# An expert layer and a low-rank layer: one rounding, the fetches and the keeping of the second layer, and two low parts moved

### What is the reference?

```python
# x (128, 128, 512), cond_8 (128, 8), 8 experts, H = 1024
expert = argmax(cond_8, axis=-1)
up   = x @ W_up[expert].T + b_up[expert]
gate = x @ W_gate[expert].T + b_gate[expert]
x = x + (silu(up) * gate) @ W_down[expert].T + b_down[expert]
h = einsum('btc,erc->bter', x, As)            # rank 16
lora = einsum('bter,eor,be->bto', h, Bs, cond_8)
x = x + x @ W_base.T + b_base + lora * 2.0
```

### What does the change do?

T3 of the next tile is rounded in the slice of j = 7 instead of in place 9. The fetch of the second layer's half 1 is issued before the raw weights of j = 6's turn instead of j = 7's, and both halves come in three parts instead of two, each with its own semaphore. In the lead, the keeping of the layer is issued behind the raw weights of its turn and spread over two turns, and the wait for it stands only ahead of T4's split. The last plain block is fetched into a free part of `w_hi` and `w_lo` instead of `y_hi` and `y_lo`, together with the others. The low parts of y's blocks B11 and B21 are taken in slice 3.

```diff
@@ -55,7 +55,7 @@
 
 
 L_A11, L_S1, L_A12, L_S2, L_S3, L_S4, L_A22 = (QW * k for k in range(7))
-L_EARLY = 4 * QW
+L_PARTS = ((L_A11, L_A12), (L_A12, L_S3), (L_S3, 7 * QW))
 L_ROW = 7 * QW
 SLICES = (0, 1, 2, 3, None, 4, 5, 6, 7, None)
 LAYER_AT = (4, 9)
@@ -182,7 +182,7 @@
         routing, onehot_ok, ranks_ok, places_ok = sem("routing"), sem("onehot_ok"), sem("ranks_ok"), sem("places_ok")
         numbers_ok, slots_ok, experts_ok, table_ok = sem("numbers_ok"), sem("slots_ok"), sem("experts_ok"), sem("table_ok")
         l_sum, l_hi_ok, l_ok, l_out = sem("l_sum"), sem("l_hi_ok"), sem("l_ok"), sem("l_out")
-        lw_in, plain_in = [sem("lw_in0"), sem("lw_in1")], sem("plain_in")
+        lw_in, plain_in = [sem(f"lw_in{part}") for part in range(len(L_PARTS))], sem("plain_in")
         w_in = [sem("w_in0"), sem("w_in1")]
         x_in = sem("x_in")
         s_in, s1_ok, s2_ok, s4_ok = sem("s_in"), sem("s1_ok"), sem("s2_ok"), sem("s4_ok")
@@ -287,9 +287,9 @@
 
         def plain_block(hi, m, c):
 
-            x_rows, y_rows = (x_hi, y_hi) if hi else (x_lo, y_lo)
+            x_rows, w_rows = (x_hi, w_hi) if hi else (x_lo, w_lo)
             row = {(0, 0): x_rows[:, X_T2, :], (0, 1): x_rows[:, X_T3, :], (1, 0): x_rows[:, X_T4, :],
-                   (1, 1): y_rows[:, X_T2, :]}[m // 2, c // 2]
+                   (1, 1): w_rows[:, 0, W_PLAIN:W_PLAIN + D]}[m // 2, c // 2]
             at = (m % 2) * QW + (c % 2) * P
             return row[:, at:at + P]
 
@@ -378,13 +378,14 @@
                 for u in range(n):
                     sp.dma_start(out[b[u]], o_sb[:, u, :, :].rearrange("p d s -> p (d s)")).then_inc(stored[u], 16)
 
-            def keep_layer():
+            def keep_layer(half, rows):
 
                 sp.wait_ge(l_ok, 9)
-                for half, rows in enumerate((y_hi, y_lo)):
-                    for m in range(2):
-                        sp.dma_start(layer[m, half].rearrange("p (o q) -> p o q", o=NX),
-                                     rows[:, :, m * QW:(m + 1) * QW].bitcast(F32)).then_inc(l_out, 16)
+                for m in range(2):
+                    sp.dma_start(layer[m, half].rearrange("p (o q) -> p o q", o=NX),
+                                 rows[:, :, m * QW:(m + 1) * QW].bitcast(F32)).then_inc(l_out, 16)
+
+            def keep_a21():
                 for half, rows in enumerate((x_hi, x_lo)):
                     sp.dma_start(a21[half], rows[:, X_T4, :].bitcast(F32)).then_inc(l_out, 16)
 
@@ -393,18 +394,17 @@
                 sp.wait_ge(prod1_ok, NR * k + LAYER_AT[m])
                 sp.wait_ge(l_out, 96)
                 slot = LAYER_AT[m] % RING
-                for part, at in enumerate((slice(0, L_EARLY), slice(L_EARLY, L_ROW))):
+                for part, (first, end) in enumerate(L_PARTS):
+                    at = slice(first, end)
                     sp.dma_start(w_hi[:, slot, at].bitcast(F32), layer[m, 0, :, at]).then_inc(lw_in[part], 16)
                     sp.dma_start(w_lo[:, slot, at].bitcast(F32), layer[m, 1, :, at]).then_inc(lw_in[part], 16)
 
-            def load_plain_layer(half, x_rows):
+            def load_plain_layer(half, x_rows, w_rows):
                 for q, at in ((X_T2, L_A11), (X_T3, L_A12)):
                     sp.dma_start(x_rows[:, q, :].rearrange("p (m q) -> p m q", m=2).bitcast(F32),
                                  layer[:, half, :, at:at + QW].rearrange("m p q -> p m q")).then_inc(plain_in, 16)
                 sp.dma_start(x_rows[:, X_T4, :].bitcast(F32), a21[half]).then_inc(plain_in, 16)
-
-            def load_plain_last(half, y_rows):
-                sp.dma_start(y_rows[:, X_T2, :].rearrange("p (m q) -> p m q", m=2).bitcast(F32),
+                sp.dma_start(w_rows[:, 0, W_PLAIN:W_PLAIN + D].rearrange("p (m q) -> p m q", m=2).bitcast(F32),
                              layer[:, half, :, L_A22:L_ROW].rearrange("m p q -> p m q")).then_inc(plain_in, 16)
 
             def raw_free(t, j):
@@ -421,12 +421,15 @@
                     raw_free(0, j)
                     if j == 2:
                         load_x(1, ahead)
-                    if j == 5:
-                        keep_layer()
                     if k < NJ:
                         load_plain(here, k)
                     else:
                         load_blocks(after, k % NJ, sums_after)
+                    if j == 5:
+                        keep_layer(0, y_hi)
+                    if j == 6:
+                        keep_layer(1, y_lo)
+                        keep_a21()
 
             def whole(k, first, tail):
                 t = k + 1
@@ -448,26 +451,23 @@
                         sp.wait_ge(a_f_ok, k + 1)
                         sp.wait_ge(table_ok, 1)
                         load_x(t + 1, ahead)
-                    if j == NJ - 1:
+                    if j == NJ - 2:
                         load_layer(k, 1)
+                    if tail and j == NJ - 1:
+
+                        sp.wait_ge(prod1_ok, last_slice)
+                        sp.wait_ge(table_ok, 1)
+                        load_plain_layer(0, x_hi, w_hi)
+                        load_plain_layer(1, x_lo, w_lo)
                     raw_free(t, j)
                     if plain:
                         load_plain(after, m % NJ)
                     else:
                         load_blocks(here if m < NJ else after, m % NJ, sums_here if m < NJ else sums_after)
-                if tail:
-
-                    sp.wait_ge(prod1_ok, last_slice)
-                    sp.wait_ge(table_ok, 1)
-                    load_plain_layer(0, x_hi)
-                    load_plain_layer(1, x_lo)
                 sp.wait_ge(gate2_ok, last_slice)
                 sp.wait_ge(table_ok, 1)
                 sp.wait_ge(o_ok, drained)
                 sp.wait_ge(table_ok, 1)
-                if tail:
-                    load_plain_last(0, y_hi)
-                    load_plain_last(1, y_lo)
                 store(G, back)
 
             def tile(t, n, back):
@@ -709,6 +709,7 @@
                         y_there(X_T1)
                         blocks(gate_ps, i % RING, L_S1, y_hi, y_lo, X_T1, True)
                         pe.wait_ge(silu_ok, NJ * t + SLICES[i - 1] + 1)
+                        pe.wait_ge(lw_in[1], 32 * (2 * k + m + 1))
                         y_there(X_B21)
                         blocks(other, i % RING, L_A12, y_hi, y_lo, X_B21, True)
                         pe.wait_ge(one_ok, r + 1)
@@ -719,7 +720,7 @@
                         low_rank(other, R_B + m * P, 0).then_inc(prod2_ok, 1)
                         downs(range(lo_n, behind))
                         pe.wait_ge(half_ok, r + 1)
-                        pe.wait_ge(lw_in[1], 32 * (2 * k + m + 1))
+                        pe.wait_ge(lw_in[2], 32 * (2 * k + m + 1))
                         y_there(X_T3)
                         blocks(chain, i % RING, L_S3, y_hi, y_lo, X_T3, False).then_inc(chain7_ok, 1)
                         downs(range(behind, hi_n))
@@ -902,9 +903,6 @@
 
             def whole(k, first, tail):
                 t = k + 1
-                if first:
-
-                    act.wait_ge(l_out, 96)
                 for i, j in enumerate(SLICES):
                     r = NR * k + i
                     chain = chain_ps[i % 2]
@@ -921,6 +919,8 @@
                     if i == 0 and first:
                         split_hid(k, G, NJ - 1)
                         split_block(t, X_B22)
+
+                        act.wait_ge(l_out, 96)
                         split_block(t, X_T4)
                     if i == 3:
                         for q in (X_T3, X_T1, X_T2, X_T4):
@@ -959,7 +959,6 @@
                         if i == NR - 1 and tail:
                             split_x(t + 1, G, 2)
                         elif i == NR - 1:
-                            split_block(t + 1, X_T3)
                             split_block(t + 1, X_B22)
                             split_block(t + 1, X_T4)
                         if layer_m == 0:
@@ -972,6 +971,8 @@
                     act.wait_ge(up2_ok, r + 1)
                     nc.scalar.activation(silu[:, j % 2, HALF:N], up2[:, :], ACT.Silu,
                                          bias=w_bias[:, j, 0:1]).then_inc(silu2_ok, 1)
+                    if j == NJ - 1 and not tail:
+                        split_block(t + 1, X_T3)
                     act.wait_ge(up_ok, NJ * t + j + 1)
                     nc.scalar.activation(silu[:, j % 2, 0:HALF], chain[:, 0:HALF], ACT.Silu,
                                          bias=w_bias[:, j, 0:1]).then_inc(silu_ok, 1)
@@ -1280,8 +1281,6 @@
 
             def whole(k, first, tail):
                 t = k + 1
-                if first:
-                    dve.wait_ge(l_out, 96)
                 for i, j in enumerate(SLICES):
                     r = NR * k + i
                     chain, other = chain_ps[i % 2], other_ps[i % 2]
@@ -1324,6 +1323,8 @@
                             split_block(t + 1, X_T4)
                         continue
 
+                    if i == 3:
```

(8 more changed lines are left out.)

### What did one profiled run look like?

One profiled execution on the slowest core, in us unless ns is written; L12 is line 12 of the kernel. 1 busy time (PEld: TensorE's weight loads), 2 busy tenths in 40 slices (PEclk: granted clock), 3 DMA queues, 4 the chain that ended last, 5 costly groups with the idle time before them and its releaser, 6 DMA issues.

```text
span 2749.7 us, 55929 instructions
## 1 busy us (share of the span) xinstructions
PE 2605.7 (95%) x17912; PEld 2443.6 (89%) x17912; DVE 1970.0 (72%) x3235; ACT 1551.3 (56%) x2892; POOL 333.5 (12%) x388
## 2 busy tenths in 40 slices
PE   6899999999999999999999999999999999999998
PEld 5788988888888899989898999899889998999998
DVE  6777878778887777777777777777777774544555
ACT  4456555565565556666666666656666653444454
POOL 3333333333333100000000000000000000000000
PEclk9999999999999999999999999999999999999999
DMA  6767676777766655545555545555545554434454
GB/s 220 258 238 261 239 266 235 247 250 251 263 242 246 212 190 192 187 168 181 189 191 191 187 167 183 189 181 193 195 163 187 189 175 161 134 116 126 153 167 146
DMA packets 255467, 545.07 MB, mean 198 GB/s; under 512 B 64433, under 2 KB 69681, under 8 KB 255281
## 3 DMA queue, kind: packets, MB, share of 16 engines
q1 hardware_dynamic: 236832, 476.97, 51.0%
q0 software_dynamic: 18432, 67.12, 6.8%
q10 hardware_dynamic: 144, 0.28, 0.0%
HBM read 472.95 MB, written 71.30 MB: 198 GB/s over the span
## 4 chain that ended last, share of the span: by engine, by line
PE 67%; DMA 9%; SPq 7%; DVE 7%; issue 6%; ACT 3%; DVEq 1%; ACTq 0%
PE y_ps L567 6%; PE y_ps L568 6%; PE y_ps L569 6%; PE up_ps L567 6%; PE up_ps L569 6%; PE up_ps L568 6%; DMA w_lo<-layer 5%; PE gate_ps L567 5%; PE gate_ps L569 5%; PE gate_ps L568 5%; PE pair_ps L567 5%; PE pair_ps L568 4%; PE pair_ps L569 4%; DMA w_bias<-we_dram 3%; SPq L346 2%
## 5 line engine op out<-in xcount | busy, mean ns | idle before, releaser
L1123 DVE TENSOR_TENSOR w_lo<-w_raw,w_hi 128x1792 fp32r<-128x1792 f32 (+1 forms) x281 | 515.8, 1836 | 195.1 <-ACT w_hi L806 191.3
L806 ACT ACTIVATE w_hi<-w_raw 128x1792 fp32r<-128x1792 f32 (+1 forms) x281 | 428.3, 1524 | 71.1 <-DMA w_bias<-we_dram 67.8
L567 PE MATMUL y_ps<-hid_hi,d_hi 128*128 128x512 f32 (+2 forms) x1120 | 423.2, 378 | 4.4 <-DVE hid_lo L1123 4.3
L567 PE MATMUL up_ps<-x_hi,w_hi 128*128 128x256 f32 (+2 forms) x1328 | 393.1, 296 | 33.1 <-DVE x_lo L1123 22.7
L568 PE MATMUL y_ps<-hid_lo,d_hi 128*128 128x512 f32 (+2 forms) x1120 | 419.6, 375 | 0.0
L569 PE MATMUL y_ps<-hid_hi,d_lo 128*128 128x512 f32 (+2 forms) x1120 | 416.4, 372 | 0.0
L569 PE MATMUL up_ps<-x_hi,w_lo 128*128 128x256 f32 (+2 forms) x1328 | 390.1, 294 | 0.0
L568 PE MATMUL up_ps<-x_lo,w_hi 128*128 128x256 f32 (+2 forms) x1328 | 390.0, 294 | 0.0
L567 PE MATMUL gate_ps<-x_hi,w_hi 128*128 128x256 f32 (+2 forms) x1120 | 331.7, 296 | 4.6 <-DVE gate L1379 4.5
L568 PE MATMUL gate_ps<-x_lo,w_hi 128*128 128x256 f32 (+2 forms) x1120 | 329.2, 294 | 0.0
L569 PE MATMUL gate_ps<-x_hi,w_lo 128*128 128x256 f32 (+2 forms) x1120 | 329.1, 294 | 0.0
(11 more groups left out here) (209 smaller groups left out, 6131.9 us busy)
## 6 DMA issues: line engine op xcount, KB each, us to landing
w_raw<-we_dram SPq DMA_DIRECT2D x433, 256.0 KB, 2.8
w_raw<-sums SPq DMA_DIRECT2D x208, 512.0 KB, 3.7
w_raw<-we_dram SPq DMA_DIRECT2D x208, 384.0 KB, 4.2
x_raw<-xt_dram SPq DMA_DIRECT2D x132, 256.5 KB
made<-we_dram POOLq DMA_DIRECT2D x64, 512.0 KB, 4.0
sums<-made POOLq DMA_DIRECT2D x64, 512.0 KB, 4.5
out<-late SPq DMA_DIRECT2D x128, 256.0 KB, 4.8
w_hi<-layer SPq DMA_DIRECT2D x52, 512.0 KB, 5.5
```

Of the source, the lines that this page charges most:

```text
L567: nc.tensor.matmul(ps, left_hi, right_hi, start=start, stop=False, skip_group_check=more)
L806: nc.scalar.activation(out, raw, ACT.Copy).then_inc(done, 1)
L1123: nc.vector.tensor_tensor(out, raw, hi, ALU.subtract).then_inc(done, 1)
```

### What were the times without the change?

| | us |
|---|---|
| median of 3 runs | 2755.23 (2753.53 to 2763.88) |
| profiled execution, its own time | 2751.52 |
| its span in the profile | 2749.7 |
| PE busy | 2605.7 (95%) |
| PEld busy | 2443.6 (89%) |
| DVE busy | 1970.0 (72%) |
| ACT busy | 1551.3 (56%) |
| POOL busy | 333.5 (12%) |
| DVE low part of a slice's weights, 281 in two forms | 515.8 |
| ACT rounding of a slice's weights, 281 in two forms | 428.3 |

### What happened to the run time?

Run time went down by 3.1%.

| | before | after |
|---|---|---|
| median, us | 2754.38 (2745.74 to 2763.88, 4 runs) | 2667.56 (2662.81 to 2673.47, 4 runs) |
| ratio of the times | | 0.9685, 95% interval 0.9648 to 0.9723 |
| span in the profile | 2749.7 | 2664.9 |
| PE busy | 2605.7 | 2588.8 |
| PE idle (span less busy) | 144.0 | 76.1 |

The kernel is 87 us faster. Of the 84.8 us between the two spans, 67.9 are idle time of TensorE, and 16.9 are busy time: the same 17,912 matmuls took less in all.

The account below looks back on a forecast made before the run. TensorE, busy 2605.7 of 2749.7 us, was taken as the bound, so only its idle time, some 144 us, could be won. The terms 48 + 20 + 8 + 4 - 5 took 75 us off 2755, giving 2680 us, range 2662 to 2704.

Parts of the forecast that it names:

- The wait for the sum at the end of place 9: Last block of slice 9: TensorE waits for VectorE's sum, 51.1 us in 25 waits; rounding T3 in slice 7 wins 48 us.
- The fetch of the second layer: Second layer's fetch: first part 0.5 MB instead of 1 MB, no longer queued behind 1.2 MB of raw weights; wins 20 us.
- The keeping in the lead: Lead: raw weights go ahead of the keeping, ending ScalarE's 12.68 us wait and TensorE's 10.8 us; wins 8 us.
- The tail: Tail: the wait for the fetch of the last plain block goes; wins 4 us.
- The two low parts of y in slice 3: Slice 3: two more low parts delay the low-rank product 0.3 us a tile, 8 us, partly repaid by slices 1 and 2; -5.

### Why was the prediction right?

The forecast was 2680 us, 2662 to 2704; the time is 2667.56 us. The main cause of the gain is the rounding of T3 in slice 7 instead of place 9: moved alone in the kernel before, it took the time from 2751.25 to 2681.76 us, 69.5 us of the 87.

- **The wait for the sum at the end of place 9** (forecast: 51.1 us of idle TensorE, 48 us of it won). The mechanism was right: VectorE no longer stands behind ScalarE's rounding of T3, its idle of 3.24 us there is gone, and so are the 25 waits. The size was too small, and this is the term that was mis-sized: 69.5 us moved alone. Every one of those waits left TensorE idle for some 2 us, and at 15 of 25 of them it was granted half clock, 1.2 GHz, for 3.4 us. The forecast counted idle time and took the busy 2605.7 us as fixed; with the rounding alone moved, TensorE's busy time fell by 14.1 us and its idle time by 57.2 us, a few of these from the fetch, which the forecast counted apart (its waits fell from 22.1 to 16.5 us). Put back into the kernel after, the same two lines cost 48 us; half clock then followed in 5 of 25 tiles only. So they were worth 48 us in one kernel and 70 us in the other, and most of the difference goes with how often the clock falls: 10 stretches more are worth 17 us.
- **The fetch of the second layer** (forecast: 20 us of 22, by smaller parts and by an order ahead of 1.2 MB of raw weights). With order and parts put back the kernel took 2680.36 us, so it was 12.8 us; with the order alone put back it took 2667.71 us, no change. The half of the reason that named the order was wrong, in the presence of the smaller parts; the order alone beside the larger parts was not run.
- **The keeping in the lead** (forecast: 8 us). With all of it issued in one turn ahead of the raw weights again the kernel took 2674.90 us, 7.3 us more; ScalarE waited 12.95 us for them, and TensorE 11.3 us in turn. Right in reason and size.
- **The tail** (forecast: 4 us). The one wait of 4.3 us for the last plain block is gone from the trace, and so is the stretch of half clock that began 0.9 us after it. This part wasn't run by itself, so its worth is not shown.
- **The two low parts of y in slice 3** (forecast: 8 us lost, 3 of them paid back, so -5). With them back in slices 1 and 2 the kernel took 2655.75 us: the move costs 11.8 us net. The sign was right; the cost in slice 3, forecast at 0.3 us a tile, was 0.2 us in the tiles after GpSimd had ended and 0.8 us in nine tiles before, in gaps ahead of the low-rank product's matmuls.
- **What the sum lacked** is a limit behind the one removed. SyncE issues the raw weights of slice 3 only 10.4 us after it begins to store the tile before, and ScalarE's copy `half` in slice 2, and TensorE behind it, wait for them: 7.6 us in 11 waits before, 23.8 us in 25 after. The forecast had no term for it.

With the terms as measured, and the tail at its wait, 69.5 + 12.8 + 7.3 + 4.3 - 11.8 is 82 us, against 87 measured. That the forecast's 75 came so near is in part luck: a clock that it left out stood on one side, and a larger cost in slice 3, a smaller gain from the fetch and the wait for raw weights on the other.

Open is what decides whether such a wait is followed by half clock: it was 1.98 us long in most tiles of either kind. That the wait brings half clock about is shown from both sides: with the rounding moved, no such stretch was left at the end of place 9, where 15 had been, and with it put back into the kernel after, 5 came.

### What carries over to other kernels?

A short idle time of TensorE that comes back in every tile costs more than itself if the granted clock falls after it: look at the clock in windows of a few us behind each such wait, and count the matmuls' slower time with the wait, not as work that is fixed. Ask in the same look what the slower work hides, for here a late load came to light in nearly every tile as soon as the clock held. And when a change has several parts, undo each by itself: one of these, the low parts gathered in slice 3, cost 12 us under a gain of 87, and one, the fetch's order, did nothing beside the smaller parts.

### What was not expected of the hardware?

TensorE's clock fell to half after single idle times of 1.98 us between long busy stretches, in one case 1.4 us after work had begun again, and came back after 3.4 us. The Trainium skill, page "TensorE: Matmul & The Clock Gate", section "HAM oscillation — how this bites in real kernels", tells of a kernel that loses clock in the wait for each next slice of its data; here it happened in 15 of 25 tiles to a TensorE busy for 95% of the span.

VectorE's low parts took nearly twice as long while GpSimd added its blocks. In the kernel after, the four low parts of y from x_sum take 2.49 us in a late tile; in an early one, under GpSimd's sums, they take 4.67 us:

```profile
544.45 4.67 DVE L1124 TENSOR_TENSOR y_lo<-x_sum,y_hi 128x512 fp32r<-128x512 f32 x4
```

```profile
544.07 1.07 POOL L523 TENSOR_TENSOR made<-made 128x256 f32<-128x256 f32 x1 [3.79 <-DMA made<-we_dram]
545.22 1.05 POOL L525 TENSOR_TENSOR made<-made 128x256 f32<-128x256 f32 x1
546.35 1.07 POOL L527 TENSOR_TENSOR made<-made 128x256 f32<-128x256 f32 x1
547.50 1.07 POOL L529 TENSOR_TENSOR made<-made 128x256 f32<-128x256 f32 x1
```

Each takes some 1.2 us there instead of 0.68. The median of these low parts before 1000 us was 0.687 us in the kernel before and 1.215 us in the kernel after, so they fell under GpSimd's work more often; with the low parts of B11 and B21 put back into slices 1 and 2 it was 1.218 us, so this is not what those two cost. The Trainium skill, page "SBUF — State Buffer", section "Who interferes with whom", says that a VectorE instruction with two SBUF inputs contends with a GpSimd instruction that reads SBUF; both have that form here, and the trace agrees with 1.2 against 0.68 us.
